# Two waits in the early strips and the order of the last stage, in a two-layer graph attention kernel on eight cores

## The chip, the cores and the metric

One Trainium2 chip, all 8 cores. Each core computes 416 or fewer of the 3327 output rows and reads everything it needs itself. The time is that of the slowest core, in microseconds (us), the median of several runs.

## The reference

Two layers over the same graph, each a residual around a normalised input (the first with sparse attention and two gates, the second with masked softmax attention):

```python
h = jnp.maximum(_layernorm(x, axis=-1), 0.0)
# layer 0: gates, exp(-leaky_relu(scores)) attention, and a plain neighbour sum
attn_a = sigmoid(concatenate([adj @ h, h], 1) @ Wa.T + ba)      # attn_b with Wb, bb
hs = h @ W_sa
e = where(adj != 0, exp(-leaky_relu(s_left[:, None] + s_right[None, :], 0.01)), 0.0)
x_a = (e / (sum(e, axis=1, keepdims=True) + 1e-05)) @ hs
x_b = adj @ (h @ W_gcnb) + b_gcnb
x = x + sigmoid(attn_a * x_a + attn_b * x_b)

h = jnp.maximum(_layernorm(x, axis=-1), 0.0)
# layer 1: softmax over nodes times softmax over edges
node_att = softmax(h @ node_w, axis=0)
g = h @ edge_w
e = where(adj > 0, g @ g.T, -9e15)
x = x + adj * (node_att * softmax(e, axis=1)) @ (h @ weight) + bias
```

x is 3327 x 256 and adj 3327 x 3327, in float32.

## The kernel before

The rows are padded to 26 tiles of 128. First come the projections, in 13 pairs of tiles. Layer 0 then goes through 13 strips of 2 tiles, each strip in 5 chunks of 5 or 6 source tiles: ScalarE takes exponentials (L438), VectorE bounds and masks them (L818), ScalarE splits off a float16 high part (L456), VectorE the low part (L764), and TensorE multiplies (L1299 the neighbour sums, L1311 the attended values). At the end of a strip its two tiles are mixed with the gates. Layer 1 holds scores for the core's own rows in two halves of columns, narrow first (tiles 2 and 3), then wide (tiles 0 and 1): a running maximum, its turn and spread over the partitions, the subtraction (L1074), the exponentials (L569, L575) and low parts (L1081), and weighted products (L1436). All engines run their own lists in the written order, and semaphores tie them, so the place of an instruction in its list sets its time. The first chunks of strip 0 are begun while the projections still run, and two tiles of accumulators in use are freed only by the mix of an earlier strip.

Of the kernel before, what the change touches and what calls it, by code (L numbers as in the profile page):

```python
# [23 lines left out]
P = 128  # L24
# [30 lines left out]
def build(nc, N, x, strips, w_all, v_all, out):  # L55
# [8 lines left out]
    CPS = len(CHUNKS)  # L64
# [7 lines left out]
    with ExitStack() as ctx:  # L72
# [3 lines left out]
        def sem(name):  # L76
            return ctx.enter_context(nc.semaphore(name))
# [107 lines left out]
        x_loaded = [sem(f"x_loaded{n}") for n in range(len(X_PARTS))]  # L185
        xin_loaded = [sem(f"xin_loaded{b}") for b in range(2)]
        ident_ok, u_ok, w_amax, amax_mm = sem("ident_ok"), sem("u_ok"), sem("w_amax"), sem("amax_mm")
        nmx_mm, z_mm = sem("nmx_mm"), sem("z_mm")
        w_pow2, w_hi, w_split = (sem(n) for n in ("w_pow2", "w_hi", "w_split"))
        dve, st_ok, norm_ok = sem("dve"), sem("st_ok"), sem("norm_ok")  # L190
        xn_ok, xt_mm, xt_hi, xt_lo = sem("xn_ok"), sem("xt_mm"), sem("xt_hi"), sem("xt_lo")
# [72 lines left out]
        SOON = {4: (0, 6), 9: (6, 16)}  # L264
        SLB0_AT = min(SOON)
        EXP_AT = {4: (0, 0, 2), 5: (0, 2, 3), 6: (0, 3, 4), 7: (0, 4, 6), 9: (1, 6, 9), 10: (1, 9, 11), 11: (2, 11, 14), 12: (2, 14, 16)}
        BOUND_AT, HIGH_AT, LOW_AT = {8: 0, 11: 1}, {8: 0}, {9: 0}
        assert all(z <= 2 * p - 2 for p, (a, z) in SOON.items())

        def group_tiles(g):  # L270
# [2 lines left out]
        MASK_LOAD_AT = {2 * CPS + 2 * n: n for n in range(T // 2)}  # L273
        MASK_AT = {k: n for n, k in enumerate([k for k in range(7 * CPS, NK) if k % CPS < 3][:T // 2])}

        FIRST_OUT = {CPS * (s + 1) + 3 - (s == 0): s for s in range(NS - 1)}
        SECOND_OUT = {CPS * (s + 1) + 4 - (s == 0): s for s in range(NS - 1)}
        MASKS = len(MASK_AT)
        Q_CHUNK = 4 * CPS + 4
        O_BANKS = [acc[2], acc[3], acc[0], acc[1]]  # L280
# [107 lines left out]
        def _(act):  # L388
# [176 lines left out]
            def exponent_high(e):  # L565

                h, a, z = EXPS[e]
                act.wait_ge(sub_ok, e + 1)
                nc.scalar.activation(p_hl[:, 0, a:z, HALVES[h][0]:HALVES[h][1]], sc[h][:, a:z], ACT.Exp, bias=lnp_hi, scale=l1scale).then_inc(p_hi, 1)  # L569

            def exponent(e):

                h, a, z = EXPS[e]
                act.wait_ge(p_hi, e + 1)
                nc.scalar.activation(sc[h][:, a:z], sc[h][:, a:z], ACT.Exp, bias=lnp, scale=l1scale).then_inc(p_full, 1)  # L575
# [13 lines left out]
            for n, (h, a, z) in enumerate(SCORES):  # L589
                if n == NORM_AT:  # L590
                    act.wait_ge(norm_ok, len(X_PARTS) + NS)
                    for u in range(UT):
                        norm(T - UT + u)
                if n == TURN_AT:
                    for u in range(UT):
                        turn_copy(T - UT + u)
                bank = SC_BANKS[n % 4][:, 0:(z - a) * (WIDTH[h] + h)].rearrange("p (t i) -> p t i", t=z - a)
                act.wait_ge(sc_mm, n + 1)
                nc.scalar.activation(sc_all[h][:, a:z], bank, ACT.Copy).then_inc(raw_ok, 1)  # L599
                if n == NARROW_END + 2:  # L600
                    maxima_in(1)
                if n == NARROW_END + 3:
                    exponent_high(0)
                if n == NARROW_END + 4:
                    exponent(0)
                if n == NARROW_END + 5:
                    exponent_high(1)
                if n == NARROW_END + 6:
                    exponent(1)
                if n == NARROW_END + 7:  # L610
                    exponent_high(2)
                if n == NARROW_END + 8:
                    act.wait_ge(zneg_ok, 1)
                    nc.scalar.activation(nodes[:, :], nodes_raw, ACT.Exp, bias=zmax_all, scale=unsc[:, G_ND:G_ND + 1], accum_out=zsum).then_inc(zexp_ok, 1)
            exponent(2)
            maxima_in(0)
            for e in range(3, 6):
                exponent_high(e)
                exponent(e)
            out_high(2)  # L620
            out_high(3)
            for e in range(6, 8):
                exponent_high(e)
                exponent(e)
            for i in OUTS[:2]:
                act.wait_ge(ot_mm, OUTS.index(i) + 1)
                nc.scalar.activation(ot[:, :, i * P:i * P + min(P, OWN - i * P)],
# [11 lines left out]
        def _(vec):  # L639
# [311 lines left out]
            def tile_sums(i):  # L951

                denominators(i)
                yield
                yield from gated(i)
                after()
                doubled(i)
                yield
                after()
                mixed(i)  # L960
# [40 lines left out]
            for k in range(CPS, NK + 5):  # L1001
                s = k // CPS - 2
                tiles = [UT * s + u for u in range(UT)]
                if CPS + 2 <= k < NK + 2:
                    split_low(k - 2)
                    next(ending, None)
                if k % CPS == 4 and s >= 0:
                    for i in tiles:
                        low(i)
                    for i in tiles:  # L1010
                        cross(i)
                if k in FIRST_OUT:
                    ending, live = tile_sums(UT * FIRST_OUT[k]), True
                if k in SECOND_OUT:
                    ending, live = tile_sums(UT * SECOND_OUT[k] + 1), True
                if k < NK:
                    bound(k, ending if live else None)
                if k in FIRST_OUT or k in SECOND_OUT:
                    for _ in ending:
                        pass  # L1020
                    live = False
                if k in SECOND_OUT:
                    ending, live = strip_end(SECOND_OUT[k]), True
                if k % CPS == 2:
                    for _ in ending:
                        pass
                    live = False
                if k in MASK_AT:
                    if k == min(MASK_AT):
                        vec.wait_ge(mask1_loaded, 16 * UT * MASKS)  # L1030
                    m = mask1[:, 2 * MASK_AT[k]:2 * MASK_AT[k] + 2, :]
                    v.tensor_scalar(m, m, MASKED, -MASKED, ALU.mult, ALU.add).then_inc(mask1_ok, 1)
                if k == Q_CHUNK:
                    for m in range(KC):
                        vec.wait_ge(q_hi, m + 1)
                        v.scalar_tensor_tensor(out=qt[:, 1, m, 0:OWN], in0=tr[m][:, 0:OWN], scalar=Q_SCALE, in1=qt[:, 0, m, 0:OWN],
                                               op0=ALU.mult, op1=ALU.subtract).then_inc(q_lo, 1)
# [79 lines left out]
            exp_low(1)  # L1117
            biggest(NARROW_END + 8)
            biggest(NARROW_END + 9)
            biggest(WIDE_END)  # L1120
            assert NARROW_END + 10 == WIDE_END
            fold(0, WIDE_END)
            vec.wait_ge(z_mm, 2)
            step(v.tensor_reduce(zsum_all, tr[1][:, 3 * P:4 * P], X, ALU.add))
            step(v.reciprocal(zinv, zsum_all))
            negate(0)

            vec.wait_ge(negm_ok, 2)
            free(v.tensor_scalar(keep[:, :], negm[:, :], 0.5 * MASKED, None, ALU.is_lt))
# [25 lines left out]
                v.scalar_tensor_tensor(out=x1own[i][0:m], in0=F_BANKS[i][0:m, 0:D], scalar=keep[0:m, i:i + 1],  # L1155
                                       in1=x1own[i][0:m], op0=ALU.mult, op1=ALU.add).then_inc(f_ok, 1)

            exp_low(2)
            less_biggest(3)
            less_biggest(4)  # L1160
            less_biggest(5)
            exp_low(3)
            less_biggest(6)
            exp_low(4)
            out_norm(2)
            out_norm(3)
            less_biggest(7)
            exp_low(5)
            out_low(2)
            out_low(3)  # L1170
            exp_low(6)
            exp_low(7)
            out_rows(2)
            out_rows(3)
            out_norm(0)
            out_norm(1)
            out_low(0)
            out_low(1)
            out_copy(0)
            out_copy(1)  # L1180
            out_rows(0)
# [3 lines left out]
        def _(pe):  # L1185
# [223 lines left out]
            for n in range(len(SCORES)):  # L1409
                if n == 2:  # L1410
                    pe.wait_ge(mix_in, T - 1)
                if n == TURN_AT:
                    for u in range(UT):
                        turn(T - UT + u)
                if n == NARROW_END + 2:
                    max_turn(1)
                if n == NARROW_END + 3:
                    max_spread(1)
                if n == NARROW_END + 4:
                    pe.wait_ge(zmax_in, 1)  # L1420
                    nc.tensor.transpose(tr[0][:, 2 * P:3 * P], zmax.broadcast_to([P, P]), ident[:, :]).then_inc(z_mm, 1)
                score(n)

            pe.wait_ge(rows_ones, 2)
# [41 lines left out]
                split_product(F_BANKS[i][0:w, 0:D], turned(i, w), wcols(WT, D)).then_inc(f_mm, 1)  # L1466

            both(0, 0)
            pe.wait_ge(zexp_ok, 1)
            pe.wait_ge(bc_ok, 1)  # L1470
            nc.tensor.transpose(tr[1][:, 3 * P:4 * P], zsum.broadcast_to([P, P]), ident[:, :]).then_inc(z_mm, 1)
            both(0, 1)
            max_turn(0)
            both(1, 0)
            max_spread(0)
            both(1, 1)
            both(2, 0)
            both(2, 1)
# [1 line left out]
            for e in range(3, 6):  # L1480
                both(e, 0)
                both(e, 1)
            out_turn(2)
            out_turn(3)
            both(6, 0)
            both(6, 1)
            out_weight(2)
            out_weight(3)
            both(7, 0)
            both(7, 1)  # L1490
            out_turn(0)
            out_turn(1)
            out_weight(0)
# [43 lines left out]
```

## Time and profile before

| | before |
|---|---|
| time, median of 3 | 453.07 us (453.05 to 454.32) |
| the profiled execution | 453.47 us, span of its slowest core 451.6 us |
| spans of the eight cores | 449.4 to 451.6 us |
| TensorE busy | 431.8 us (96%) |
| VectorE busy | 404.0 us (89%) |
| ScalarE busy | 356.2 us (79%) |
| TensorE's granted clock | 1.0 on every core |

The span is from the first to the last instruction of a core in the profiled execution, and is a little shorter than the time. Busy shares are averages over stages with different limits. In the page's forty slices TensorE is at nine tenths or more in 32, and the last one has 6 tenths.

### The profile page before, as it was taken

The numbers are of one execution on the slowest core, as the hardware profiler recorded it, in microseconds if no ns is written. First come the engines' busy times: TensorE is split into PE (matmuls) and PEld (weight loads), VectorE is DVE, ScalarE is ACT, GpSimd is POOL, SyncE is SP. The second block draws the span as 40 slices with busy tenths as digits, with TensorE's granted clock in tenths as the row PEclk, the third lists the DMA queues.
The fourth block names the chain that finished last, engine by engine and source line by source line (L and its number), as shares of the span: only waits on it lengthen the run. The fifth ranks groups of instructions, "written<-read, shape, count | busy, mean of one in ns | idle before, by whom it ended". The sixth has DMA issues, their size and how long they took to land.

```text
span 451.6 us, 10557 instructions; the slowest of 8 cores (449.4 to 451.6 us)
## 1 busy us (share of the span) xinstructions
PE 431.8 (96%) x4083; PEld 377.9 (84%) x4083; DVE 404.0 (89%) x955; ACT 356.2 (79%) x704; POOL 75.2 (17%) x131
## 2 busy tenths in 40 slices
PE   8688989998999999999999999999999999999986
PEld 8677878887878888888888888888888888988774
DVE  1898879989999999999999999999999994858985
ACT  1235789899998999899889898989899843648692
POOL 1136400124424222313010101010100000000000
PEclk9999999999999999999999999999999999999999
DMA  6927400294878595778565656565666210920001
GB/s 179 295 53 108 75 1 2 35 135 54 118 110 131 84 162 99 104 131 126 98 104 89 105 82 104 86 109 89 107 88 113 31 47 25 265 65 0 2 1 38
DMA packets 38530, 41.24 MB, mean 91 GB/s; under 512 B 5680, under 2 KB 29392, under 8 KB 38480
## 3 DMA queue, kind: packets, MB, share of 16 engines
q0 software_dynamic: 16432, 24.93, 39.7%
q1 hardware_dynamic: 21280, 14.69, 11.7%
q10 hardware_dynamic: 768, 0.95, 0.7%
q8 instruction: 32, 0.52, 0.5%
q14 instruction: 18, 0.15, 0.1%
HBM read 61.65 MB, written 3.83 MB: 145 GB/s over the span
## 4 chain that ended last, share of the span: by engine, by line
PE 70%; DVE 15%; ACT 9%; DMA 3%; issue 2%; SPq 0%; DVEq 0%; ACTq 0%
PE acc L1299 28%; PE acc L1311 27%; PE acc L242 4%; DVE work L818 3%; DMA work<-in_w 3%; ACT work L438 3%; DVE yv L805 2%; PE acc L1436 2%; ACT yv L575 1%; ACT work L569 1%; DVE work L764 1%; PE turn L1202 1%; ACT work L456 1%; DVE stats L726 1%; PE acc L1384 1%
## 5 line engine op out<-in xcount | busy, mean ns | idle before, releaser
L1311 PE MATMUL acc<-yv,work 128*128 128x257 f16 x1352 | 168.5, 273 | 2.1 <-DVE work L764 2.1
L1299 PE MATMUL acc<-yv,work 128*128 128x258 f16 x1352 | 169.1, 273 | 1.0 <-DVE mix L948 1.0
L1311 PEld LDWEIGHTS acc<-yv,work 128*128 128x128 f16 x1352 | 130.9, 97 | 20.5 <-DVE work L764 2.7
L1299 PEld LDWEIGHTS acc<-yv,work 128*128 128x128 f16 x1352 | 130.7, 97 | 19.7 <-DVE mix L948 1.3
L438 ACT ACTIVATE work<-work,bcol 128x256 f32<-128x256 f32 x338 | 142.3, 502 | 5.5 <-DVE work L764 5.4
L818 DVE SCALAR_TENSOR_TENSOR work<-work 128x256 f32<-128x256 f32 (+3 forms) x181 | 116.2, 645 | 1.7 <-ACT work L438 1.7
L764 DVE SCALAR_TENSOR_TENSOR work<-work 128x1280 f16<-128x1280 f16 (+1 forms) x65 | 100.0, 1540 | 1.8 <-ACT work L456 1.8
L456 ACT ACTIVATE work<-work 128x1280 f16<-128x1280 f32 (+1 forms) x65 | 84.9, 1307 | 10.4 <-DVE work L818 9.1
L344 POOL DMA_DIRECT2D work<-in_strips x65 | 35.4, 544 | 239.7 <-PE acc L1311 221.1
L242 PE MATMUL acc<-whi,ht 128*128 128x256 f16 (+2 forms) x224 | 39.8, 274 | 5.6 <-DVE ht L752 4.1
L242 PE MATMUL acc<-wlo,ht 128*128 128x256 f16 (+2 forms) x112 | 30.6, 274 | 0.0
L242 PEld LDWEIGHTS acc<-whi,ht 128*128 128x128 f16 (+1 forms) x224 | 21.9, 98 | 9.8 <-DVE ht L752 3.5
L1436 PE MATMUL acc<-work 128*128 128x257 f16 (+1 forms) x208 | 25.4, 273 | 1.4 <-DVE work L1081 1.3
L1436 PEld LDWEIGHTS acc<-work 128*128 128x128 f16 (+1 forms) x208 | 19.0, 97 | 6.9 <-DVE work L1081 2.3
L494 ACT ACTIVATE tg<-acc,rab,half_sm 128x1 f32<-128x1 f32 x52 | 15.3, 346 | 10.7 <-PE acc L1311 10.7
L599 ACT ACTIVATE yv<-acc 128x512 f32<-128x512 f32 (+2 forms) x22 | 12.4, 577 | 9.3 <-PE acc L1385 9.3
L1059 DVE TENSOR_TENSOR work<-work,yv 128x512 f32<-128x512 f32 (+2 forms) x20 | 13.4, 669 | 5.9 <-ACT yv L599 5.4
L380 POOL DMA_DIRECT2D mask<-in_strips x26 | 18.6, 723 | 0.0
L401 ACT ACTIVATE hparts<-xin,shift,rstd 128x256 f16<-128x256 f32 x26 | 15.5, 594 | 3.2 <-DVE shift L719 3.2
L1244 PE MATMUL acc<-ident 128*128 128x128 f16 x232 | 15.4, 235 | 2.1 <-POOL ident_bf L336 2.1
L499 ACT ACTIVATE mix<-mix 128x256 f32<-128x256 f32 x26 | 10.8, 415 | 7.9 <-DVE mix L948 7.8
L1244 PEld LDWEIGHTS acc<-ident 128*128 128x128 f16 x232 | 15.1, 107 | 2.1 <-POOL ident_bf L336 2.1
(173 smaller groups left out, 542.7 us busy)
## 6 DMA issues: line engine op xcount, KB each, us to landing
work<-in_strips POOLq DMA_DIRECT2D x52, 320.0 KB, 4.9
work<-in_strips POOLq DMA_DIRECT2D x13, 384.0 KB, 4.7
xin<-in_x SPq DMA_DIRECT2D x13, 256.0 KB, 2.9
work<-h_rows SPq DMA_DIRECT2D x2, 1536.0 KB, 12.3
mask<-in_strips POOLq DMA_DIRECT2D x13, 128.0 KB, 5.3
h_rows<-hparts SPq DMA_DIRECT2D x13, 128.0 KB, 1.8
mask<-in_x SPq DMA_DIRECT2D x2, 768.0 KB, 14.5
mask<-in_strips POOLq DMA_DIRECT2D x13, 80.0 KB, 5.5
```

What stands on the lines that cost most here:

```text
L242: mm = nc.tensor.matmul(psum, a, c, start=(n == 0), stop=(n == len(terms) - 1))
L344: pool.dma_start(a_ring[:, k % AR, 0:z - a, :], strips[s, :, a:z, :]).then_inc(adj_ready[k % AR], 16)
L380: pool.dma_start(mask1[:, a:a + 2, n * SW:n * SW + w], strips[n, :, a:a + 2, 0:w]).then_inc(mask1_loaded, 16)
L401: nc.scalar.activation(hparts[:, n % 4, 0, :], src, ACT.Relu, bias=shift[:, n:n + 1], scale=rstd[:, n:n + 1]).then_inc(hi_ok, 1)
L438: nc.scalar.activation(w_ring[:, k % WR, j - a, :], slb[:, s * SW:(s + 1) * SW], ACT.Exp, bias=bcol[:, j:j + 1], scale=-0.99).then_inc(exp ...
L456: nc.scalar.activation(x_ring[:, k % XR, 0, 0:z - a], w_ring[:, k % WR, 0:z - a], ACT.Copy, scale=1.0 / (FINE + 1.0)).then_inc(part_hi, 1)
L764: v.scalar_tensor_tensor(out=x_ring[:, k % XR, 1, 0:z - a], in0=x_ring[:, k % XR, 0, 0:z - a], scalar=-FINE, in1=w_ring[:, k % WR, 0:z - a ...
L818: ins = v.scalar_tensor_tensor(out=w, in0=w, scalar=TOP, in1=a_ring[:, k % AR, b - a:c - a], op0=ALU.min, op1=ALU.mult)
L1244: nc.tensor.transpose(idle_bank[:, 0:P], ident16[:, :], ident16[:, :])
L1299: nc.tensor.matmul(bank_a(i)[:, 0:D + 2], a_ring[:, k % AR, j - a, c], yv[:, j, (Y_HI, Y_LO)[q], :], start=(j == 0 and q == 0), stop=(j == ...
L1311: mm = nc.tensor.matmul(bank_w(i)[:, 0:D + 1], x_ring[:, k % XR, q, j - a, c], yv[:, j, (V_HI, V_CROSS)[q], 0:D + 1], start=(j == 0 and q ...
L1436: mm = nc.tensor.matmul(O_BANKS[i][0:w, 0:D + 1], p_hl[:, q, t, i * P:i * P + w], rows[:, t, q, 0:D + 1], start=(t == 0 and q == 0), stop= ...
```

## The change

The bound of chunk 0 is written in pair 7 of the projections, not pair 8. The mix of strip 1 is written in chunks 12 and 13, not 13 and 14, and what is left of the strip end before it is drained first. In the last stage the node sum's turn stands ahead of the last score, and the spread of the wide half's maxima right behind their turn; the wide half's first two subtractions stand ahead of the low part of exponent 2; and out_high, out_norm, out_turn, out_weight and out_rows of tiles 2 and 3 are placed anew among the last exponents and products.

```diff
@@ -185,7 +185,7 @@
         x_loaded = [sem(f"x_loaded{n}") for n in range(len(X_PARTS))]
         xin_loaded = [sem(f"xin_loaded{b}") for b in range(2)]
         ident_ok, u_ok, w_amax, amax_mm = sem("ident_ok"), sem("u_ok"), sem("w_amax"), sem("amax_mm")
-        nmx_mm, z_mm = sem("nmx_mm"), sem("z_mm")
+        nmx_mm, z_mm, z_in = sem("nmx_mm"), sem("z_mm"), sem("z_in")
         w_pow2, w_hi, w_split = (sem(n) for n in ("w_pow2", "w_hi", "w_split"))
         dve, st_ok, norm_ok = sem("dve"), sem("st_ok"), sem("norm_ok")
         xn_ok, xt_mm, xt_hi, xt_lo = sem("xn_ok"), sem("xt_mm"), sem("xt_hi"), sem("xt_lo")
@@ -264,7 +264,7 @@
         SOON = {4: (0, 6), 9: (6, 16)}
         SLB0_AT = min(SOON)
         EXP_AT = {4: (0, 0, 2), 5: (0, 2, 3), 6: (0, 3, 4), 7: (0, 4, 6), 9: (1, 6, 9), 10: (1, 9, 11), 11: (2, 11, 14), 12: (2, 14, 16)}
-        BOUND_AT, HIGH_AT, LOW_AT = {8: 0, 11: 1}, {8: 0}, {9: 0}
+        BOUND_AT, HIGH_AT, LOW_AT = {7: 0, 11: 1}, {8: 0}, {9: 0}
         assert all(z <= 2 * p - 2 for p, (a, z) in SOON.items())
 
         def group_tiles(g):
@@ -273,8 +273,8 @@
         MASK_LOAD_AT = {2 * CPS + 2 * n: n for n in range(T // 2)}
         MASK_AT = {k: n for n, k in enumerate([k for k in range(7 * CPS, NK) if k % CPS < 3][:T // 2])}
 
-        FIRST_OUT = {CPS * (s + 1) + 3 - (s == 0): s for s in range(NS - 1)}
-        SECOND_OUT = {CPS * (s + 1) + 4 - (s == 0): s for s in range(NS - 1)}
+        FIRST_OUT = {CPS * (s + 1) + 3 - (s <= 1): s for s in range(NS - 1)}
+        SECOND_OUT = {CPS * (s + 1) + 4 - (s <= 1): s for s in range(NS - 1)}
         MASKS = len(MASK_AT)
         Q_CHUNK = 4 * CPS + 4
         O_BANKS = [acc[2], acc[3], acc[0], acc[1]]
@@ -609,19 +609,18 @@
                     exponent(1)
                 if n == NARROW_END + 7:
                     exponent_high(2)
-                if n == NARROW_END + 8:
+                if n == NARROW_END + 5:
                     act.wait_ge(zneg_ok, 1)
                     nc.scalar.activation(nodes[:, :], nodes_raw, ACT.Exp, bias=zmax_all, scale=unsc[:, G_ND:G_ND + 1], accum_out=zsum).then_inc(zexp_ok, 1)
             exponent(2)
             maxima_in(0)
-            for e in range(3, 6):
+            for e in range(3, 7):
                 exponent_high(e)
                 exponent(e)
             out_high(2)
             out_high(3)
-            for e in range(6, 8):
-                exponent_high(e)
-                exponent(e)
+            exponent_high(7)
+            exponent(7)
             for i in OUTS[:2]:
                 act.wait_ge(ot_mm, OUTS.index(i) + 1)
                 nc.scalar.activation(ot[:, :, i * P:i * P + min(P, OWN - i * P)],
@@ -1010,6 +1009,8 @@
                     for i in tiles:
                         cross(i)
                 if k in FIRST_OUT:
+                    for _ in ending:
+                        pass
                     ending, live = tile_sums(UT * FIRST_OUT[k]), True
                 if k in SECOND_OUT:
                     ending, live = tile_sums(UT * SECOND_OUT[k] + 1), True
@@ -1117,13 +1118,14 @@
             exp_low(1)
             biggest(NARROW_END + 8)
             biggest(NARROW_END + 9)
+            vec.wait_ge(z_mm, 2)
+            v.tensor_reduce(zsum_all, tr[1][:, 3 * P:4 * P], X, ALU.add).then_inc(z_in, 1)
             biggest(WIDE_END)
             assert NARROW_END + 10 == WIDE_END
             fold(0, WIDE_END)
-            vec.wait_ge(z_mm, 2)
-            step(v.tensor_reduce(zsum_all, tr[1][:, 3 * P:4 * P], X, ALU.add))
+            negate(0)
+            vec.wait_ge(z_in, 1)
             step(v.reciprocal(zinv, zsum_all))
-            negate(0)
 
             vec.wait_ge(negm_ok, 2)
             free(v.tensor_scalar(keep[:, :], negm[:, :], 0.5 * MASKED, None, ALU.is_lt))
@@ -1155,27 +1157,27 @@
                 v.scalar_tensor_tensor(out=x1own[i][0:m], in0=F_BANKS[i][0:m, 0:D], scalar=keep[0:m, i:i + 1],
                                        in1=x1own[i][0:m], op0=ALU.mult, op1=ALU.add).then_inc(f_ok, 1)
 
-            exp_low(2)
             less_biggest(3)
             less_biggest(4)
+            exp_low(2)
             less_biggest(5)
             exp_low(3)
             less_biggest(6)
             exp_low(4)
+            less_biggest(7)
             out_norm(2)
             out_norm(3)
-            less_biggest(7)
             exp_low(5)
+            exp_low(6)
             out_low(2)
             out_low(3)
-            exp_low(6)
             exp_low(7)
-            out_rows(2)
-            out_rows(3)
             out_norm(0)
             out_norm(1)
             out_low(0)
             out_low(1)
+            out_rows(2)
+            out_rows(3)
             out_copy(0)
             out_copy(1)
             out_rows(0)
@@ -1419,6 +1421,10 @@
                 if n == NARROW_END + 4:
                     pe.wait_ge(zmax_in, 1)
                     nc.tensor.transpose(tr[0][:, 2 * P:3 * P], zmax.broadcast_to([P, P]), ident[:, :]).then_inc(z_mm, 1)
+                if n == WIDE_END:
+                    pe.wait_ge(zexp_ok, 1)
+                    pe.wait_ge(bc_ok, 1)
+                    nc.tensor.transpose(tr[1][:, 3 * P:4 * P], zsum.broadcast_to([P, P]), ident[:, :]).then_inc(z_mm, 1)
                 score(n)
 
             pe.wait_ge(rows_ones, 2)
@@ -1466,13 +1472,10 @@
                 split_product(F_BANKS[i][0:w, 0:D], turned(i, w), wcols(WT, D)).then_inc(f_mm, 1)
 
             both(0, 0)
-            pe.wait_ge(zexp_ok, 1)
-            pe.wait_ge(bc_ok, 1)
-            nc.tensor.transpose(tr[1][:, 3 * P:4 * P], zsum.broadcast_to([P, P]), ident[:, :]).then_inc(z_mm, 1)
             both(0, 1)
             max_turn(0)
+            max_spread(0)
             both(1, 0)
-            max_spread(0)
             both(1, 1)
             both(2, 0)
             both(2, 1)
@@ -1480,14 +1483,14 @@
             for e in range(3, 6):
                 both(e, 0)
                 both(e, 1)
+            both(6, 0)
+            both(6, 1)
+            both(7, 0)
             out_turn(2)
             out_turn(3)
-            both(6, 0)
-            both(6, 1)
+            both(7, 1)
             out_weight(2)
             out_weight(3)
-            both(7, 0)
-            both(7, 1)
             out_turn(0)
             out_turn(1)
             out_weight(0)
```

## Rows read from the trace of the kernel before

**Rows 1.** Timeline of the projections: start us, us, engine, line, operation, [idle before <-releaser].

```profile
57.98 1.48 ACT L456 ACTIVATE work<-work 128x1536 f16<-128x1536 f32 x1 [2.59 <-DVE work L818]
...
61.77 0.28 PE L242 MATMUL acc<-whi,ht 128*128 128x262 f16 x1 [0.90 <-DVE ht L752]
```

**Rows 2.** Timeline of VectorE and TensorE where strip 2 begins.

```profile
122.06 1.48 DVE L764 SCALAR_TENSOR_TENSOR work<-work 128x1280 f16<-128x1280 f16 x1
...
124.64 1.26 PE L1311 MATMUL acc<-yv,work 128*128 128x257 f16 x10
126.94 1.50 PE L1299 MATMUL acc<-yv,work 128*128 128x258 f16 x12 [1.03 <-DVE mix L948]
```

**Rows 3.** Timeline of the last stage.

```profile
423.05 1.66 DVE L1081 SCALAR_TENSOR_TENSOR work<-work,yv 128x1440 f16<-128x1440 f16 x1
...
441.33 0.96 DVE L1081 SCALAR_TENSOR_TENSOR work<-work,yv 128x768 f16<-128x768 f16 x1 [0.23 <-ACT yv L575]
...
444.00 1.50 PE L1436 MATMUL acc<-work 128*128 128x257 f16 x12
```

## The prediction

> The kernel is bound by TensorE nearly throughout (96% busy), so time falls only where TensorE itself waits, or in the last stage, where it depends on ScalarE and VectorE in turn.
>
> Projections: ScalarE stood 2.59 us for the bound of chunk 0, and fell so far behind that TensorE later lost 0.90 us on a turned pair [rows 1]. Bounded a pair sooner, chunk 0 is ready when ScalarE asks; the masking takes 1.75 us of VectorE, which has that slack. I count 0.9 us gained, perhaps a little more as the columns also come sooner.
>
> Strip 1's mix: TensorE waits 1.03 us for it [rows 2], and this goes. But the sums of the first tile (about 1.7 us of VectorE) now stand ahead of chunk 11's low part, which ended at 123.54 and is read at 124.64 [rows 2]. So some 0.6 us returns as a new wait: 0.4 us gained.
>
> Last stage: the first subtraction of the wide half stood behind the low part of exponent 2 (1.66 us, from 423.05) [rows 3]. With the spread right behind the turn and that low part moved back, ScalarE's chain of exponents begins about 1.4 us sooner. At its end the last weighted products began at 444.00, though their last input was there at 442.29 [rows 3], because the output's weight products stood between; now these come after. That is another 1.2 us, of which 0.6 us is given back, since the rows of tiles 2 and 3 now stand ahead of the turned copies of 0 and 1. I count 2.0 us.
>
> Sum: 0.9 + 0.4 + 2.0 = 3.3 us off 453.07, so 449.8 us, with a range of 448.4 to 451.6.
>
> The strongest way to the other side: the low part of exponent 2 comes two subtractions later (about 2.8 us), and if TensorE can't fill that time and ScalarE, asked for the node weights sooner, holds the last scores, the new order loses more than the tail gives, and the time is about 454.6 us.
>
> Chances: faster by over 0.3% 0.85, within 0.3% 0.11, slower by over 0.3% 0.04.

## The result and the profile after

The kernel is faster, by less than half of what was forecast.

| | before | after |
|---|---|---|
| time, median of 20 runs | 453.71 us | 452.35 us |
| ratio, 95% interval | | 0.9968 (0.9959 to 0.9978) |
| median span of a core, in the undisturbed executions | 450.7 us | 449.2 us |
| the profiled execution, span of its slowest core | 451.6 us | 452.2 us |

The core spans of before are those of 29 executions run beside the first experiments. The 0.3% is 1.4 us. Executions in which the cores of one die ran at a lower granted clock and some per cent longer are left out of every time and ratio here. The profiled span does not show it, for the spans of the eight cores lie from 447.9 to 452.2 us, and the slowest one lost its time before the change acts (last section). So the traces are compared by a ruler, a set of marks that leaves the start out. It begins where TensorE turns the last pair of the projections, and its marks are the first neighbour sum of strip 0, the first weighted product of the last stage, and the end of TensorE's last product. Every mark is a start in TensorE's timeline of one core (the last is start and length), and on all eight cores of a kernel the stretches between them agree within 0.05 us. Ahead of the ruler the change moves nothing on TensorE: on core 3 the seven pairs ahead of it take 23.59 us before and 23.60 us after. Core 3 is used throughout this table, since its clock was 1.000 in all eight kernels.

| us | turned pair to first neighbour sum | to first weighted product | to the end of the last product | sum |
|---|---|---|---|---|
| before | 10.42 | 345.79 | 32.37 | 388.58 |
| the change | 10.11 | 346.27 | 30.72 | 387.10 |
| bound of chunk 0 alone | 10.12 | 345.79 | 32.38 | 388.29 |
| mix of strip 1 alone | 10.43 | 346.14 | 32.38 | 388.95 |
| last stage alone | 10.43 | 345.90 | 30.72 | 387.05 |
| the change, own rows added later | 10.12 | 346.39 | 30.72 | 387.23 |
| the change, last weight's low part first | 9.04 | 346.30 | 30.72 | 386.06 |
| the change, own rows cut short | 10.11 | 345.50 | 30.72 | 386.33 |

By this ruler the change takes off 1.48 us, which is what the times say. It gains 0.31 us in the projections, loses 0.48 us in the middle, and gains 1.65 us in the last stage.

The waits of TensorE after, on core 2 (also at a clock of 1.000), from 50 to 440 us; the columns are total us, times, and the longest:

```profile
PE acc L1313 <- DVE work L763: 2.4, 3, 1.5
PE turn L1281 <- DVEq L849: 0.9, 1, 0.9
PE acc L242 <- DVE ht L751: 0.6, 1, 0.6
PE acc L1301 <- DVE mix L947: 0.6, 1, 0.6
PE turn L1405 <- DVE negm L1070: 0.5, 1, 0.5
```

The wait for a turned pair is still there, 0.6 us for the 0.90 us of [rows 1]. The wait for a mix is still there too, 0.6 us for the 1.03 us of [rows 2]. It is not the same one, as the timeline of TensorE after shows:

```profile
123.76 0.72 PE L1313 MATMUL acc<-yv,work 128*128 128x257 f16 x5 [0.31 <-DVE work L763]
...
129.40 0.73 PE L1204 MATMUL turn<-ident,hparts 128*128 128x128 f16 x8
129.97 1.27 PE L1301 MATMUL acc<-yv,work 128*128 128x258 f16 x10
...
148.84 1.50 PE L1301 MATMUL acc<-yv,work 128*128 128x258 f16 x12 [0.58 <-DVE mix L947]
```

and the same places before:

```profile
131.81 0.61 PE L1202 MATMUL turn<-ident,hparts 128*128 128x128 f16 x8
132.26 1.27 PE L1299 MATMUL acc<-yv,work 128*128 128x258 f16 x10
...
150.38 0.83 PE L1299 MATMUL acc<-yv,work 128*128 128x258 f16 x6
```

On this core the ruler begins at 60.27 us before and at 58.66 us after. The product behind the first turned tiles starts 71.99 us later before and 71.31 us after, so TensorE is 0.68 us ahead there. Its first product in a bank that strip 2's mix must free starts 90.11 us later before and 90.18 us after. All the lead of the first two parts is gone, at a wait that the kernel before did not have.

### The profile page after: what moved, and what is told of

Same layout as the page of the kernel before. It is cut to its first block, busy times and chain, and to the rows that moved or that the text cites. A ratio compares the mean times of both kernels' runs of the same rounds, so it can differ in the third digit from the quotient of the medians.

```text
span 452.2 us, 10557 instructions; the slowest of 8 cores (447.9 to 452.2 us)
## 1 busy us (share of the span) xinstructions
PE 434.0 (96%) x4083; PEld 378.8 (84%) x4083; DVE 404.8 (90%) x955; ACT 356.4 (79%) x704; POOL 76.5 (17%) x131
## 4 chain that ended last, share of the span: by engine, by line
PE 67%; DVE 19%; ACT 6%; DMA 4%; issue 4%; SPq 0%; DVEq 0%; ACTq 0%
PE acc L1301 25%; PE acc L1313 25%; DVE work L817 5%; PE acc L242 5%; DMA mask<-in_x 4%; PE acc L1442 3%; ACT work L438 3%; DVE yv L804 2%; DVE work L763 2%; DVE yv L1075 1%; ACT work L456 1%; PE turn L1204 1%; PE acc L1386 1%; PE acc L1387 1%; PE acc L1385 1%
## 5 line engine op out<-in xcount | busy, mean ns | idle before, releaser
L817 DVE SCALAR_TENSOR_TENSOR work<-work 128x256 f32<-128x256 f32 (+3 forms) x181 | 116.4, 647 | 1.7 <-ACT work L438 1.7
L242 PE MATMUL acc<-whi,ht 128*128 128x256 f16 (+2 forms) x224 | 42.5, 285 | 6.5 <-DVE ht L751 4.6
L242 PE MATMUL acc<-wlo,ht 128*128 128x256 f16 (+2 forms) x112 | 32.0, 286 | 0.0
L725 DVE BATCH_NORM_STATS2 stats<-mask 128x6 f32<-128x256 f32 x20 | 7.2, 413 | 11.0 <-DMA mask<-in_x 11.0
```

Of the source, the lines that this page charges most:

```text
L242: mm = nc.tensor.matmul(psum, a, c, start=(n == 0), stop=(n == len(terms) - 1))
L817: ins = v.scalar_tensor_tensor(out=w, in0=w, scalar=TOP, in1=a_ring[:, k % AR, b - a:c - a], op0=ALU.min, op1=ALU.mult)
```

## The experiments

**The bound alone.** `bound_alone` is the kernel before with

```diff
-        BOUND_AT, HIGH_AT, LOW_AT = {8: 0, 11: 1}, {8: 0}, {9: 0}
+        BOUND_AT, HIGH_AT, LOW_AT = {7: 0, 11: 1}, {8: 0}, {9: 0}
```

> Chunk 0 bounded in pair 7, and nothing else changed. Theory (the bound's gain is real but small, since ScalarE's split of chunk 0 also waits for the last weight's low part, which moved behind the bound): from TensorE's last turned pair of the projections to its first neighbour sum 10.1 us for 10.4 before, and these 0.3 us stay to the end; 0.3 us off the time, 452.8 to 453.5 us beside 453.4. Rival (the whole 0.9 us is gained, and lost only later): 9.5 us in that stretch.

Measured: 10.12 us in the first stretch, 345.79 us in the second. By the traces the bound alone gains 0.3 us and these last to the end, as the theory said; the rival's 9.5 us is not there. The time fell by more, 453.08 us for 453.98 us, ratio 0.9971 (0.9955 to 0.9988, so 0.5 to 2.0 us). The median span of a core fell by 0.3 us (450.7 to 450.4 us), and that of the slowest core by 0.9 us (452.2 to 451.3 us). So the rest is in the slowest cores alone. In the profiled executions the cores of one kernel differ by up to 2.1 us ahead of the ruler and hardly on it, which puts the rest in the start; that this edit changes the start is shown by nothing, and where the rest comes from stays open.

**The mix alone.** `mix_alone` is the kernel before with

```diff
-        FIRST_OUT = {CPS * (s + 1) + 3 - (s == 0): s for s in range(NS - 1)}
-        SECOND_OUT = {CPS * (s + 1) + 4 - (s == 0): s for s in range(NS - 1)}
+        FIRST_OUT = {CPS * (s + 1) + 3 - (s <= 1): s for s in range(NS - 1)}
+        SECOND_OUT = {CPS * (s + 1) + 4 - (s <= 1): s for s in range(NS - 1)}
...
                 if k in FIRST_OUT:
+                    for _ in ending:
+                        pass
```

> The mix of strip 1 one chunk sooner, and nothing else changed. Theory (VectorE runs back to back through strips 1 to 3, the next mix is then what TensorE waits for, and VectorE comes 0.7 us later to it, most of that from the residual of strip 1's second tile, which takes 0.95 us and not 0.41 us while GpSimd adds the own rows): the 1.03 us wait for strip 1's mix goes, a new wait of about 0.6 us for strip 2's mix stands in strip 3, and from the first neighbour sum to the first weighted product the stretch is 0.4 us longer than the 345.8 us of before. Rival (the mix gained what the first strips show, and the loss in the middle belongs to another part of the change): that stretch is 0.5 us shorter.

Measured: 346.14 us for 345.79 us, 0.35 us longer. The 1.03 us wait is gone and one of 0.6 us for strip 2's mix stands in its place. The time was 454.62 us for 453.98 us, ratio 1.0012 (0.9992 to 1.0033), which cannot be told from no change by itself; the ruler can tell. By the ruler this part of the change costs time.

**The last stage alone.** `last_alone` is the change with the two edits above undone.

> The new order of the last stage alone. Theory (this part is all of the gain): the time falls by 1.5 us, ratio 0.9967, the stretch from the first weighted product to the last turned output is 28.1 us for 30.0. Rival (the last stage gains 0.6 us or less by itself, since part of it hangs on the earlier strips): ratio 0.9985 or more.

Measured: 452.57 us for 453.98 us, ratio 0.997 (0.9951 to 0.9988), and 28.13 us from the first weighted product to the last turned output for 29.97 us (443.15 less 415.02 us, 444.79 less 414.82 us). The ruler gives 1.53 us off in all: 1.65 us in the last stage, less 0.11 us in the scores, where the node sum's turn now stands. The rival falls. The three parts alone sum to 1.45 us (0.29 less 0.37 plus 1.53); the change measured 1.48 us, so they hardly act on each other.

**The own rows later.** `own_later` is the change with

```diff
-                if k % CPS == 3 and k >= 2 * CPS and UT * (k // CPS - 2) < OT:
+                if k in (2 * CPS + 3, 3 * CPS + 4):
                     keep_own(k // CPS - 2)
```

It came from VectorE's timeline of the change, where the residual (L968) of strip 1's second tile is stretched:

```profile
131.21 0.89 DVE L817 SCALAR_TENSOR_TENSOR work<-work 128x512 f32<-128x512 f32 x1
132.03 0.94 DVE L968 SCALAR_TENSOR_TENSOR xin<-mix,xin 128x256 f32<-128x256 f32 x1
132.90 0.41 DVE L817 SCALAR_TENSOR_TENSOR work<-work 128x256 f32<-128x256 f32 x1
```

and from GpSimd's, over the same microseconds:

```profile
131.61 1.08 POOL L350 TENSOR_TENSOR wlo<-xin,vecs 128x256 f32<-128x256 f32 x1
133.05 0.84 POOL L350 TENSOR_TENSOR wlo<-xin,vecs 128x256 f32<-128x256 f32 x1 [0.36 <-DVE xin L968]
```

> The whole change, with GpSimd's addition of strip 1's own rows issued one chunk later. Theory (that addition stretches VectorE's residual of strip 1's second tile and so delays strip 2's mix): the residual takes about 0.42 us, strip 2's mix comes 0.5 us sooner, TensorE's 0.58 us wait for it shrinks to under 0.15 us, and the stretch from the first neighbour sum to the first weighted product is 0.5 us shorter than the 346.3 us of the change. Rival (VectorE is late because of the drained strip end and the two mixes being written together, not because of GpSimd): the residual stays at 0.95 us or the wait stays over 0.4 us.

Measured: no gain, 346.39 us, and the wait for strip 2's mix was 0.7 us. The time was 452.82 us for 453.98 us, ratio 0.9976 (0.9955 to 0.9997). VectorE and GpSimd in this kernel:

```profile
131.83 0.41 DVE L968 SCALAR_TENSOR_TENSOR xin<-mix,xin 128x256 f32<-128x256 f32 x1
...
135.63 0.72 DVE L659 TENSOR_SCALAR rstd<-var 128x2 int32<-128x2 int32 x1
136.27 0.68 DVE L817 SCALAR_TENSOR_TENSOR work<-work 128x512 f32<-128x512 f32 x1
136.87 0.69 DVE L662 SCALAR_TENSOR_TENSOR tmp<-rstd 128x2 f32<-128x2 f32 x1
```

```profile
135.44 2.10 POOL L350 TENSOR_TENSOR wlo<-xin,vecs 128x256 f32<-128x256 f32 x2
```

The residual is back at 0.41 us, as expected, but two small steps of two elements a partition, 0.15 us each in the change, now take 0.72 and 0.69 us under the moved additions. The cost moved to other instructions and did not shrink: the run could not decide, and asked for one that takes the addition away.

**The own rows cut short.** `own_short` is the change with

```diff
-                    nc.gpsimd.tensor_tensor(x1own[i], xin[:, s % 2, u], vecs[:, V_BW - V_BG:V_BW - V_BG + D], ALU.add).then_inc(own_kept, 1)
+                    w = 8 if s == 1 else D
+                    nc.gpsimd.tensor_tensor(x1own[i][:, 0:w], xin[:, s % 2, u, 0:w], vecs[:, V_BW - V_BG:V_BW - V_BG + w], ALU.add).then_inc(own_kept, 1)
```

> The whole change, with GpSimd's addition of strip 1's own rows cut to 8 of 256 columns (the other columns of output tiles 2 and 3 lack their residual). Theory (VectorE sets when strip 2's mix comes, and is 0.9 us late by what this addition takes from it): VectorE's work that overlapped it returns to its length, strip 2's mix comes 0.9 us sooner, TensorE's 0.58 us wait for it goes, no new wait stands behind it, and the stretch from the first neighbour sum to the first weighted product is 345.5 us, 0.7 us shorter than in the change and 0.3 us shorter than before. Rival (the wait for strip 2's mix comes from the order of the mixes alone): it stays over 0.4 us.

This kernel leaves out the residual of 248 columns in output tiles 2 and 3.

Measured: 345.50 us, where 345.5 us was expected. The residual took 0.42 us, and TensorE has no wait for a mix left. VectorE's last step of that mix in the change (core 2, ruler at 58.66 us):

```profile
148.30 0.48 DVE L947 SCALAR_TENSOR_TENSOR mix<-acc,den,mix 128x256 f32<-128x256 f32 x1
```

here (core 3, ruler at 58.81 us):

```profile
131.91 0.42 DVE L969 SCALAR_TENSOR_TENSOR xin<-mix,xin 128x256 f32<-128x256 f32 x1
...
147.45 0.48 DVE L948 SCALAR_TENSOR_TENSOR mix<-acc,den,mix 128x256 f32<-128x256 f32 x1
```

and before (core 2, ruler at 60.27 us):

```profile
149.54 0.48 DVE L948 SCALAR_TENSOR_TENSOR mix<-acc,den,mix 128x256 f32<-128x256 f32 x1
```

Start plus length less the ruler: the mix is done at 90.12 us in the change, 89.12 us here and 89.75 us before. Without the additions VectorE is 1.00 us sooner. The time was 451.52 us for 453.66 us, ratio 0.995 (0.9932 to 0.9967).

**The last weight's low part first.** `weight_sooner` is the change with

```diff
-                if p - 1 in LATE_HIGH:
+                if p - 1 in LATE_HIGH[:2]:
                     weight_low(EARLY + LATE_HIGH.index(p - 1))
+                if p == LATE_HIGH[2]:
+                    weight_low(EARLY + 2)
```

It came from ScalarE's timeline of the change, beside VectorE's:

```profile
56.06 1.48 ACT L456 ACTIVATE work<-work 128x1536 f16<-128x1536 f32 x1 [2.29 <-DVE wlo L788]
```

```profile
51.98 1.75 DVE L817 SCALAR_TENSOR_TENSOR work<-work 128x1536 f32<-128x1536 f32 x1
...
55.75 0.21 DVE L788 SCALAR_TENSOR_TENSOR wlo<-work,wscale,whi 128x2 f16<-128x2 f32 x1
```

The bound ended at 53.7 us, but ScalarE was released at 56.0 us, and the profile names another releaser than in [rows 1]: the low part of the last weight group (`wlo`).

> The whole change, with the last weight group's low part computed in pair 7 ahead of the bound of chunk 0, and not in pair 8. Theory (the bound sooner brought 0.3 us and not 0.9 us because ScalarE's split of chunk 0, which overwrites the raw weights, waits for that low part too): ScalarE's 2.29 us wait before the split falls under 0.2 us, the split starts 4.8 us and not 2.6 us before TensorE's last turned pair, the 0.60 us that TensorE waits for a turned pair goes, the stretch to the first neighbour sum is 9.5 us for 10.12 us, and 0.6 us more is gained to the end. Rival (TensorE is held in the projections by VectorE's own backlog, not by ScalarE's): ScalarE's wait goes, but the stretch stays at 10.0 to 10.1 us.

Measured, ScalarE in this kernel:

```profile
55.30 1.49 ACT L456 ACTIVATE work<-work 128x1536 f16<-128x1536 f32 x1 [0.36 <-DVE work L817]
```

The wait fell to 0.36 us, and the wait of TensorE for a turned pair is no longer among its waits. The split starts 4.52 us before the last turned pair (59.82 us). The first stretch is 9.04 us, so 1.07 us were gained where 0.6 us was expected: the theory holds, with a wait a little over the 0.2 us it named and a price that was too low. Start to start, 0.75 us of it went at the wait for the turned pair, 0.20 us at a short stop behind it and 0.10 us at a later turn. The time was 450.78 us for 453.66 us, ratio 0.994 (0.9925 to 0.9955). The rival falls.

## Why the prediction was wrong

Times "on the ruler" are counted from where TensorE turns the last pair of the projections, behind the start that varies from core to core.

Forecast were 3.3 us off (449.8 us), as 0.9 us in the projections, 0.4 us at strip 1's mix and 2.0 us in the last stage. Measured were 1.4 us off by the times and 1.48 us by the traces. The main cause of the outcome: nearly all of the gain is the new order of the last stage, which alone takes 1.53 us off the traced stretch and brought the time from 453.98 to 452.57 us. On the same stretch the bound in pair 7 alone takes off 0.29 us, and the sooner mix of strip 1 alone adds 0.37 us.

- **That TensorE bounds the kernel and only its own waits count: right**, but for strips 1 to 3 the waits have to be followed further than the first one. From 50 to 90 us behind the ruler's start VectorE had no gap over 0.04 us before, and one of 0.14 us after, and it sets when each mix comes.

- **The projections: the step that failed is "chunk 0 is ready when ScalarE asks".** The bound of chunk 0, written a pair sooner, was to end ScalarE's wait of 2.59 us for it, and with it 0.9 us of TensorE's. The bound itself did end 2.6 us sooner on the ruler. ScalarE's split of chunk 0 writes over the raw weights, so it also waits until the last weight group's low part is done. VectorE computes that part in pair 8, and the bound now stood ahead of it. ScalarE still waited 2.29 us for 2.59 us before. With that low part ahead of the bound the wait was 0.36 us and the stretch from the last turned pair to the first neighbour sum 9.04 us for 10.11 us in the change and 10.42 us before. So the mechanism was right and worth 1.4 us, more than the 0.9 us forecast, and the second condition of the wait let only 0.3 us of it through.

- **Strip 1's mix: the step that failed is "some 0.6 us returns as a new wait: 0.4 us gained", as the only price.** The mix, written a chunk sooner, was to end TensorE's wait of 1.03 us for it. The 1.03 us wait went, and the new wait, for chunk 11's low part, was 0.31 us, even less than forecast. TensorE did arrive at the turned tiles 0.68 us ahead, with the projections' 0.3 us in it. The next mix, that of strip 2, had kept its place. Before, VectorE finished it 0.36 us before TensorE's product started (89.75 and 90.11 us on the ruler); after, TensorE would have come 0.7 us sooner and VectorE finished 0.37 us later, at 90.12 us. So a wait that the old kernel did not have, 0.58 us by the profile, took the whole lead. With the mix part alone, the stretch from the first neighbour sum to the first weighted product grew from 345.79 to 346.14 us.

- **Why VectorE was later, though it has the same work.** It came to this region 0.3 us ahead and left it 0.37 us behind. Of these 0.67 us, 0.53 us is one instruction, the residual of strip 1's second tile, which took 0.94 us for 0.41 us while GpSimd added that strip's own rows, and 0.14 us is the new gap, ahead of the mix of that tile. In the old order the same additions cost two other instructions 0.2 us each (0.89 us for 0.68 us, 1.68 us for 1.48 us), as they still do in the change; the residual then kept its 0.41 us:

```profile
135.56 0.89 DVE L818 SCALAR_TENSOR_TENSOR work<-work 128x512 f32<-128x512 f32 x1
136.37 0.41 DVE L969 SCALAR_TENSOR_TENSOR xin<-mix,xin 128x256 f32<-128x256 f32 x1
...
137.65 1.68 DVE L764 SCALAR_TENSOR_TENSOR work<-work 128x1280 f16<-128x1280 f16 x1
```

  With the additions in the change cut to 8 of 256 columns, strip 2's mix came 1.00 us sooner, TensorE's wait went, and the stretch was 345.50 us, shorter than before the change. With the additions only moved a chunk later, nothing was gained (346.39 us): two other instructions were stretched by 0.57 and 0.54 us.

- **The last stage: right in its mechanism, with 1.65 us for 2.0 us**, less 0.11 us that the node sum's turn adds to the scores. The forecast was 1.4 us for a sooner chain of exponents and 1.2 us at the tail, with 0.6 us given back. The first weighted product and ScalarE's first exponent of the wide half, on core 2 before:

```profile
416.48 2.47 PE L1436 MATMUL acc<-work 128*128 128x257 f16 x20
...
425.88 1.24 ACT L569 ACTIVATE work<-yv,cvec 128x1024 f16<-128x1024 f32 x1 [1.56 <-DVE yv L1074]
```

  and after:

```profile
415.06 4.88 PE L1442 MATMUL acc<-work 128*128 128x257 f16 x40
...
423.04 1.24 ACT L569 ACTIVATE work<-yv,cvec 128x1024 f16<-128x1024 f32 x1 [1.36 <-DVE yv L1075]
```

  The exponent starts 7.98 us after the first weighted product for 9.40 us before, 1.42 us sooner, as forecast. The last weighted product ends 26.78 us after that mark for 29.02 us before (441.84 less 415.06 us, 445.50 less 416.48 us), 2.24 us sooner. So the tail gave 0.82 us beyond the chain, and its term of 1.2 us was mis-sized, as TensorE's backlog set its start:

```profile
432.71 7.95 PE L1442 MATMUL acc<-work 128*128 128x257 f16 x70 [0.48 <-DVE work L1082]
...
438.49 0.96 DVE L1082 SCALAR_TENSOR_TENSOR work<-work,yv 128x768 f16<-128x768 f16 x1 [0.16 <-ACT yv L575]
440.50 0.58 PE L1463 MATMUL turn<-ident,hparts 128*128 128x128 f16 x8
...
441.01 0.83 PE L1442 MATMUL acc<-work 128*128 128x257 f16 x6
...
444.29 0.28 PE L242 MATMUL acc<-whi,ht 128*128 128x256 f16 x1 [0.48 <-DVE ht L1151]
```

  The last input of the weighted products is there at 439.45 us, and the last products start at 441.01 us, because 70 products run on end behind a wait of 0.48 us and the turns of tiles 2 and 3 stand between. The price was 0.59 us for the 0.6 us forecast, in part by luck: the 2.24 us are 1.84 us at the last turned outputs, which now wait behind the weight products of tiles 2 and 3, and 1.65 us at the end. The forecast named only the rows of tiles 2 and 3 ahead of the copies, which stand in the last 0.19 us. The edits of this stage were not tried one by one, so this split is read from the timelines and not shown by runs.

- **The strongest way to the other side did not come.** The low part of exponent 2, moved back, held nothing up: it ended at 426.24 us (424.59 and 1.65 us), inside TensorE's run of 92 products from 421.09 to 432.22 us. What is missing from the 3.3 us is 0.6 us in the projections, 0.8 us at the mix and 0.5 us in the last stage, all the same way.

## What to carry to other kernels

A wait that the profile puts down to one releaser can have more than one condition, and the one that came first is hidden; before pricing it, read every semaphore that the waiting instruction has ahead of it, and ask which of them the change itself moves later. Where the engine that feeds the busy one has next to no gap, moving its work forward can, as here, move the wait to the next of its deadlines, so follow the same kind of wait into the next rounds and compare each slack with the shift (here 0.36 us). Compare kernels on a ruler that starts behind the noisy part: the bound in pair 7 alone was plainly worth 0.3 us in the traces, where the times gave 0.9 us.

## What the runs showed of the hardware

A tiny VectorE instruction paid as much as one of 256 elements when it met a GpSimd addition. Two steps of two elements a partition rose from 0.15 to 0.72 and 0.69 us, and the residual of 256 elements from 0.41 to 0.94 us, so each paid 0.53 to 0.57 us. Each ended behind a GpSimd addition. The addition from 131.61 us for 1.08 us ended at 132.69 us, the residual at 132.97 us. Of the two additions from 135.44 us the first, 0.89 us long, ended at 136.33 us, the first small step at 136.35 us; the second at 137.54 us, the second small step at 137.56 us. That looks like waiting for the whole instruction, not like sharing. The bound (L817) that stands between the two small steps kept its 0.68 us. The Trainium skill describes such a wait in "SBUF — State Buffer", section "SBUF: two separate sides": the port pair that VectorE and GpSimd share is an exclusive lock, and whichever starts first, a GpSimd operation or a VectorE operation in a two-port mode or with two inputs from SBUF, holds it for its whole instruction. The three stretched instructions agree with it, if the first small step, with its one input, ran in such a mode, which no view shows. One row does not: the bound that began at 131.21 us, 0.40 us ahead of the addition, took 0.89 us for 0.68 us all the same.

The start of a core varies more than the change moves. The ruler's start lay between 58.2 and 60.3 us on the eight cores before, and between 58.1 and 62.4 us after. The latest, core 4 after, is the slowest core of the profiled execution; its windows (busy us of each engine with the number of instructions, granted clock, DMA share, GB/s):

```profile
10.00:20.00 10.00, 8.20 (x133) 7.83 (x130) 7.47 (x36) 0.00 (x0) 2.18 (x4) 1.00 0.99 254
20.00:25.00 5.00, 1.50 (x8) 1.06 (x9) 4.90 (x21) 2.49 (x5) 0.00 (x0) 0.74 0.80 273
25.00:30.00 5.00, 5.00 (x28) 3.59 (x27) 4.64 (x20) 1.26 (x3) 2.18 (x4) 0.58 0.07 23
30.00:35.00 5.00, 4.67 (x43) 4.02 (x42) 3.57 (x12) 2.73 (x6) 1.75 (x3) 1.00 0.33 37
```

TensorE was busy 8.20 of 10 us, then 1.50 of 5 us, with a single wait of 3.68 us for VectorE. Its granted clock averaged 0.74 over that window and 0.58 over the next, so it stood at the lower of its two levels (1.2 GHz for 2.4 GHz) for about half of the first and over four fifths of the second, before it returned to 1.00. What set off the late start was not tried.
